# Fetching 30 of 32 tiles of the last network's second pass during its slot update

### What does this kernel compute?

```python
h = gelu(concat([x, slot_mean]) @ w1 + b1)
alpha = softmax over the top 8 of 64 of (h @ w2 + b2) / (abs(tau) + 0.1)   # 4096 x 64
si = (alpha.T @ x) / alpha.sum                                               # 64 x 1024
S_new = GRU(si, S)                     # Wih, Whh: 3072 x 1024
S_comm = attention among the 64 slots  # wq, wk, wv
y = layernorm(S_new + S_comm) * ln_g + ln_b
out = (alpha @ (y @ wvp + bvp)) @ wo + bo        # plus the network's input
```

### Which lines change?

Each of the 32 tiles gets a place of its own for the second pass, but for the last two. Tiles 0 to 7 stay in `xt`; 8 to 19 go to the three `Wih` buffers, 20 and 21 to the `wq`/`wk` half of `W[0]`, 22 to 25 to `wv`, 26 to 29 to `wvp`; 30 and 31 go to `xt[0]` and `xt[1]` once the stores of tiles 0 and 1 have landed. A group is read when the product that reads those weights last has ended. The loads of the norm's factors (`flngc`, `flnbc`) stand between the third and the fourth group. Loads count on one semaphore for each group, stores on one for all but the first two. A constant row of ones, read only by the first of the two networks, moves from a buffer of the whole kernel into that network's own.

```diff
         if not first:
-            e_y = [ev(f"y{i}", range(i, 32, 8), 16) for i in range(8)]
-            e_st = [ev(f"st{i}", range(i, 32, 8), 16) for i in range(8)]
+            groups = [range(0, 4), range(4, 8), range(8, 12), range(12, 16),
+                      range(16, 20), range(20, 22), range(22, 26),
+                      range(26, 30), range(30, 31), range(31, 32)]
+            e_y = [ev(f"y{i}", g, 16) for i, g in enumerate(groups)]
+            grp = {t: i for i, g in enumerate(groups) for t in g}
+            fl = [w[:].rearrange("p a b -> p (a b)") for w in (*W[1:4], wv_, wvp_)]
+            f4 = [[w[:, 2048 * i:2048 * (i + 1)].bitcast(F32) for i in range(4)]
+                  for w in fl]
+            xs = (xt + f4[0] + f4[1] + f4[2]
+                  + [w0[:, 4096 + 2048 * i:6144 + 2048 * i].bitcast(F32)
+                     for i in range(2)] + f4[3] + f4[4] + xt[0:2])
+            e_s01 = [ev(f"s2_{i}", [i], 16) for i in range(2)]
+            e_st = ev("st0", range(2, 32), 16)
...
             for g in range(32):
                 p2v.wait_ge(a, (g, 1))
-                e_st[g % 8].inc(a.dma_start(out=x_out[g * 128:(g + 1) * 128, :],
-                                            in_=xt[g % 8]), g)
+                ins = a.dma_start(out=x_out[g * 128:(g + 1) * 128, :], in_=xs[g])
+                (e_s01[g] if g < 2 else e_st).inc(ins, g)
...
-                e_y[g % 8].wait_ge(v, g)
+                e_y[grp[g]].wait_ge(v, groups[grp[g]][-1])
...
-                    x = xt[g % 8][:, h * 512:(h + 1) * 512]
+                    x = xs[g][:, h * 512:(h + 1) * 512]
...
-            for g in range(8):
-                if first:
-                    break
-                if g < 4:
-                    d_["LN"].wait_ge(s_, ("LN", 28 + g))
-                ldy(g)
-            mvv.wait_ge(s_, "Sn")
-            for i, (dst, src) in enumerate(((lng, "flngc"), (lnb, "flnbc"))):
-                e_w["ln"].inc(s_.dma_start(out=dst, in_=dram[src][:, :]), i)
             if first:
+                ldln()
                 return
-            for g in range(8, 32):
-                ldy(g)
-            for i in range(8):
-                e_st[i].wait_ge(s_, 24 + i)
+            d_["LN"].wait_ge(s_, ("LN", 31))
+            ldy(groups[0])
+            ldy(groups[1])
+            for k in range(2):
+                mp.wait_ge(s_, ("gi", 2 * k + 1))
+                ldy(groups[2 + k])
+            mp.wait_ge(s_, ("gi", 5))
+            ldln()
+            ldy(groups[4])
+            mp.wait_ge(s_, "k")
+            ldy(groups[5])
+            mp.wait_ge(s_, "v1")
+            ldy(groups[6])
+            mp.wait_ge(s_, "sv")
+            ldy(groups[7])
+            for g in (30, 31):
+                e_s01[g - 30].wait_ge(s_, g - 30)
+                ldy(groups[g - 22])
+            e_st.wait_ge(s_, 31)
```

More of the change, by code:

```diff
@@ L255, in build @@
     onesb = sb("onesb_s", (128, 72), BF16)
-    onesf = sb("onesf_s", (128, 144), F32)
     cvals = sb("cvals_s", (128, 8), F32)
@@ L270, in f @@
                              (maskB, "maskB"),
-                             (onesb, "onesb"), (onesf, "onesf"),
+                             (onesb, "onesb"),
                              (cvals, "cvals")):
@@ L715, in emit_ffn @@
             tau = fsb("tau", (1, 4), F32)
+            onesf = fsb("onesf", (1, 128), F32)
             hst = [aT[:, 2048 + i * 1024:3072 + i * 1024].bitcast(F32)
@@ L843, in pe @@
                 pre_v.wait_ge(t, "tau")
-                pre_p.inc(t.matmul(psL[:, 0:1], onesf[0:1, 0:128], tau[0:1, 2:3],
+                pre_p.inc(t.matmul(psL[:, 0:1], onesf[:], tau[0:1, 2:3],
                                    start=True, stop=True), "sm")
@@ L1343, in sp @@
                 e_0["b"].inc(s_.dma_start(out=tau[0:1, 0:1], in_=dram["ftau"][:, :]), 2)
-                e_0["b"].inc(s_.dma_start(out=bst[0:1, 0, 0, 0:1],
-                                          in_=dram["ftau"][:, :]), 3)
+                e_0["b"].inc(s_.dma_start(out=onesf[:], in_=dram["onesf"][0:1, 0:128]),
+                             3)
             for g in range(4):
@@ L1382, in sp, with ldy, ldln @@
             e_w["ca"].inc(s_.dma_start(out=S0f, in_=dram["fslot"][:, :]), 4)
[L1384 to L1388, removed]
-            for g in range(8):
-                if first:
-                    break
-                if g < 4:
-                    d_["LN"].wait_ge(s_, ("LN", 28 + g))
-                ldy(g)
-            mvv.wait_ge(s_, "Sn")
-            for i, (dst, src) in enumerate(((lng, "flngc"), (lnb, "flnbc"))):
-                e_w["ln"].inc(s_.dma_start(out=dst, in_=dram[src][:, :]), i)
+            def ldy(gs):
+                for g in gs:
+                    e_y[grp[g]].inc(s_.dma_start(
+                        out=xs[g], in_=x_in[g * 128:(g + 1) * 128, :]), g)
+            def ldln():
+                mvv.wait_ge(s_, "Sn")
+                for i, (dst, src) in enumerate(((lng, "flngc"), (lnb, "flnbc"))):
+                    e_w["ln"].inc(s_.dma_start(out=dst, in_=dram[src][:, :]), i)
             if first:
+                ldln()
                 return
-            for g in range(8, 32):
-                ldy(g)
-            for i in range(8):
-                e_st[i].wait_ge(s_, 24 + i)
+            d_["LN"].wait_ge(s_, ("LN", 31))
[17 more added lines that the diff above has]
+            e_st.wait_ge(s_, 31)
         blk.tensor(pe)
```

### What did one profiled run look like?

One profiled execution on the slowest core, in us unless ns is written; L12 is line 12 of the kernel. 1 busy time (PEld: TensorE's weight loads), 2 busy tenths in 40 slices (PEclk: granted clock), 3 DMA queues, 4 the chain that ended last, 5 costly groups with the idle time before them and its releaser, 6 DMA issues.

```text
span 2415.7 us, 43084 instructions; the slowest of 8 cores (2402.4 to 2415.7 us)
## 1 busy us (share of the span) xinstructions
PE 1770.4 (73%) x14656; PEld 995.9 (41%) x14810; DVE 1473.1 (61%) x2438; ACT 1022.7 (42%) x1560; POOL 843.9 (35%) x709
## 2 busy tenths in 40 slices
PE   4979999898556753577888878877888787567653
PEld 2434444444333321344554545544555555233310
DVE  4355747553265544677777777777777766367443
ACT  0057575757243411244445444444445454245200
POOL 1000000000121102367666666667666676311000
PEclk9989999998779875689999999999999999789765
DMA  9313323122499974301222111211221200399559
GB/s 205 60 36 99 112 80 119 67 71 88 108 218 212 207 123 108 122 19 45 71 71 71 62 57 50 71 62 53 71 71 62 71 27 27 106 226 225 129 159 328
DMA packets 92726, 251.72 MB, mean 104 GB/s; under 512 B 13249, under 2 KB 21569, under 8 KB 92516
## 3 DMA queue, kind: packets, MB, share of 16 engines
q1 hardware_dynamic: 52020, 179.06, 22.8%
q0 software_dynamic: 35888, 53.13, 14.9%
q10 hardware_dynamic: 4608, 16.78, 1.9%
HBM read 234.17 MB, written 67.90 MB: 125 GB/s over the span
## 4 chain that ended last, share of the span: by engine, by line
PE 50%; DVE 18%; issue 10%; DMA 8%; ACT 8%; POOL 4%; DVEq 1%; SPq 0%; ACTq 0%; POOLq 0%
PE bF L1794 9%; PE aF L412 6%; PE bF L1908 5%; PE aF L430 4%; ACT Wslot L487 3%; PE aO L445 3%; PE aS L464 3%; PE bF L1732 2%; PE bF L1804 2%; DMA out<-xout 2%; PE f_F L896 2%; PE bF L1780 2%; DVE b_Pb L2223 2%; ACT hfeat L2011 1%; DVE b_khf L2202 1%
## 5 line engine op out<-in xcount | busy, mean ns | idle before, releaser
L487 ACT ACTIVATE Wslot<-aS,cvals_s 128x1024 bf16<-128x1024 f32 (+3 forms) x384 | 327.2, 900 | 174.8 <-PE aS L464 174.0
L1697 POOL TENSOR_TENSOR xout<-b_m,b_hf 128x1024 bf16<-128x1024 bf16 x128 | 269.6, 2123 | 150.6 <-DVE b_m L2167 110.2
L1794 PE MATMUL bF<-xout,Wslot 128*128 128x256 bf16 x2048 | 252.2, 283 | 23.5 <-DVE xin L2136 10.0
L1794 PEld LDWEIGHTS bF<-xout,Wslot 128*128 128x128 bf16 x2048 | 202.2, 101 | 74.2 <-issue 43.0
L618 POOL TENSOR_SCALAR ave<-amv 128x1 f32<-128x1 f32 x32 | 8.3, 260 | 455.1 <-DVE amv L500 455.1
L2167 DVE TENSOR_TENSOR b_m<-bB,b_xx 128x1024 bf16<-128x1024 f32 x128 | 155.5, 1216 | 12.9 <-POOL xout L1697 8.8
L464 PE MATMUL aS<-aQf,aKf 64*128 64x512 bf16 (+3 forms) x768 | 131.9, 339 | 26.6 <-ACT Wslot L487 20.1
L445 PE MATMUL aO<-aVaug,Wslot 128*128 128x65 bf16 x2304 | 129.3, 198 | 25.3 <-DVE Wslot L552 24.8
L1908 PE MATMUL bF<-Wslot,b_ygT 128*128 128x512 bf16 x481 | 119.0, 390 | 16.4 <-DVE htok L2255 15.0
L445 PEld LDWEIGHTS aO<-aVaug,Wslot 128*128 128x128 bf16 x2304 | 91.1, 100 | 81.2 <-issue 69.5
L2011 ACT ACTIVATE hfeat<-bF 128x512 bf16<-128x512 f32 x128 | 76.0, 594 | 96.9 <-PE bF L1794 96.3
(11 more groups left out here) (302 smaller groups left out, 3857.3 us busy)
## 6 DMA issues: line engine op xcount, KB each, us to landing
xin<-x1d SPq DMA_DIRECT2D x64, 512.0 KB, 8.4
xin<-x3d SPq DMA_DIRECT2D x48, 512.0 KB, 9.1
xin<-x SPq DMA_DIRECT2D x32, 512.0 KB, 4.6
xout<-x SPq DMA_DIRECT2D x32, 512.0 KB, 4.4
x1d<-xout SPq DMA_DIRECT2D x32, 512.0 KB, 2.9
x2d<-xin SPq DMA_DIRECT2D x32, 512.0 KB, 5.5
xin<-x2d SPq DMA_DIRECT2D x32, 512.0 KB, 4.1
x3d<-xin SPq DMA_DIRECT2D x32, 512.0 KB, 3.0
```

What stands on the lines that cost most here:

```text
L487: e_ex.inc(a.activation(Pk[:, :, qo:512], psS[i % 2][:, :, 0:512 - qo], AF.Exp, bias=cvals[:, 1:2], scale=0.125), s)
L1697: return eng.tensor_tensor(dst, mm[:].rearrange("p (a o q) -> p a o q", a=2, o=2), hf[n % 2][:, 2 * s:2 * s + 2, :].unsqueeze(1).broadcast_to(
L1794: mm = t.matmul(ps[:, o * 256:(o + 1) * 256], w[:, dc, oc * 128:(oc + 1) * 128], mixb[:, sl, dc, :], start=(dc == 0), stop=(dc == NDC - 1))
```

### How fast was the old version?

| | us |
|---|---|
| median of three runs | 2416.51 (2414.18 to 2422.39) |
| profiled execution | 2417.27 |
| its span on the slowest core, core 6 | 2415.7 |
| spans of the eight cores | 2402.4 to 2415.7 |
| last network: first load of x3d | 2096.6 |
| slot update: sum of the slots' input complete, first product with Wih | 2266.0, 2269.3 |
| second pass: first add, start of the last add | 2323.5, 2409.6 |

### Did it help?

The edit saved 1.7% of the run time.

The changed kernel takes 0.9826 of the time of the kernel before (95% interval 0.9804 to 0.9847), which makes 2374.5 us against 2416.55, 42 us less; 2379 us was forecast, with the range 2366 to 2392. The plain median of the four timed runs, 2412.64 us, says little, because in two of them one die ran at a lower clock (2451.38 and 2447.17 us), so the ratio goes by the other two (2378.1 and 2376.35 us) and two further runs (2374.08 and 2372.54 us). The profiled run took 2378.1 us, its slowest core, core 3, 2376.6 us.

A forecast was written before the change was run, and what follows sets the result against it. The second pass was taken as bound by its transfers; moving 22 of 24 loads into the slot update would cut it from 92 to about 55 us, 37 us less, giving 2379 us, between 2366 and 2392.

The forecast's parts named there:

- What bounds the pass: Last network's second pass, 92 us: bound by transfers, 29.4 MB at about 320 GB/s, with the 16 DMA engines full.
- The sum of the new pass, 55 us: Second pass after the change: stores 45.9 us, two to three loads 4 us, 1.3 us before, some 3 us last landing.
- VectorE would not take over: Second pass: VectorE needs 32 x 1.29 = 41 us, less than the transfers of 50 us.
- The update would not grow: Slot update: norm's factors, now behind 16 tiles instead of 8, still come with 8 us or more of slack.
- The way to the other side: Second pass: 32 stores at 2.9 us need 93 us, factors 8 us late, so 2425 us; chance of slower 0.02.

### Why was the prediction right?

**The main cause.** Before the change the second pass was as long as its transfers: 29.4 MB in 92.2 us, with the 16 DMA engines at a share of 0.97. The change moves 10.4 MB of reads (12.58 MB before, 2.18 after) into the slot update, where in three successive stretches the DMA engines were busy for 0.50, 0.11 and 0.01 of their time, and the pass shrinks to 53.9 us. That is 38.3 of the 39.1 us between the two profiled spans. It is shown and not only argued: with all 22 tiles in their new places but read after the update, the kernel took 0.9991 of the time of the kernel before (0.997 to 1.0012), and with 14 of them read late 0.9906 (0.987 to 0.9942), against 0.9826 for the change. The whole chip agrees: the passes of its eight cores have a median of 91.6 us before, 88.1 with the 22 tiles late and 54.2 with the change.

**What bounds the pass.** The prediction said the transfers, from a DMA share of 1.02 beside a VectorE that was busy for 8.3 us of 20. Right. It did not name a rival that gives the same 92 us: the ring of eight buffers before the change, in which a load waits for the store of eight tiles earlier, 23 us for a store and a load to land. Those landing times of 10 to 13 us are mostly queueing: a lone store landed in 2.9 us, and with about half of the stores left out most landed in 2.6. As the main cause the ring fell: with every tile in its new place, no ring, and the 22 tiles read late, the kernel took 0.9991 of the time before. The passes were 3 to 4 us shorter so, which is the most that the ring can claim of the 38 us.

**The sum of the new pass, 55 us.** Measured 53.9; that it came so close is partly luck. The stores were put at 45.9 us of all engines and took 84.8% of a 55 us stretch, 46.6. The loads left over were put at two to three tiles and 4 us; they were 2.18 MB, four tiles, and 11.8%, 6.5 us: the two that wait for the first stores, and about two of the four issued last in the update, which were not in when the pass began. The 3 us for a last landing were counted on top of the transfers, but lie within them: stores and loads together took 53.1 us of the 53.9. So two terms were off, by some 3 us each, in opposite directions. The forecast of 37 us less compares with 38.3 us in the pass, 39.1 in the profiled spans and 42 in the ratio of the runs; the profiled run of the changed kernel was the slowest of the four behind that ratio.

**VectorE would not take over,** because its adds, put at 41 us, are shorter than the transfers. Right, though the busy share hides it: in the changed pass VectorE is busy for 20.00 us of 20, yet without any products and adds the stretch from the first store to the end was 53.5 us against 52.6. The stores lag behind the adds: the last one issued lands 15.5 us later. With 15 of the 32 stores left out that shrank to 3.1 us, and the pass to 41.6 us, set by VectorE's 38 us of adds and that last landing.

**The update would not grow,** because the load that it still waits for, that of the norm's factors, would come in time behind 16 tiles, with 8 us or more to spare. Right. From the first step behind the slots' sum to the first add it took 57.5 us before (2266.03 to 2323.48) and 56.6 after (2266.12 to 2322.67), although the DMA engines were at 0.99 and 1.03 in two of its stretches. The factors landed by some 2298.7 us and were wanted at 2309.0; the product that uses them followed VectorE's own work by 0.17 us in both traces.

**The way to the other side,** stores alone at the 2.9 us of a lone store, did not come about: 32 stores took 46.6 us of all engines, 1.46 each. The 2.9 us run from the issue of a store to its landing; in a full queue the landings follow each other faster than that.

### What carries over to other kernels?

When a stretch is as long as its bytes, look for an earlier stretch in which the DMA engines idle and for memory whose contents are no longer needed there: each tile moved was worth its transfer time, some 1.8 us here (24 loads took 43.7 us of all engines in the pass before; the pass gave back 38.3 us for 10.4 MB, about 20 tiles). A place for every tile instead of a ring of eight, with the reads left in the same stretch, was worth 3 to 4 us of the pass and nothing that the time of the kernel showed. An engine at 100% of a stretch is not yet its limit: ask what is still running after its last instruction, and whether the end moves when its work is left out. The landing times of 10 to 13 us in the full queue were the length of the queue and not a latency to hide: the same store landed in 2.6 us when about half of the stores were left out.

### What did the runs show of the hardware that was not expected?

The rate at a full DMA share was not one number. In the changed kernel, from 2310 to 2380 us in 40 slices, core 3 and its neighbour core 2, then cores 5 and 4 (GB/s in each slice; every core counts from the start of its own span):

```profile
core 3 of [0, 1, 2, 3, 4, 5, 6, 7], span 2376.6 us
...
GB/s 68 5 5 9 84 204 316 239 410 410 405 335 222 375 391 414 393 363 353 351 353 351 342 353 344 351 349 360 346 358 360 389 421 428 417 417 171 14 0 0
```

```profile
core 2 of [0, 1, 2, 3, 4, 5, 6, 7], span 2367.2 us
...
GB/s 410 361 112 407 316 260 407 389 405 421 417 353 225 297 316 407 403 363 342 351 356 351 344 353 349 356 349 358 346 349 358 131 2 0 0 0 0 0 0 0
```

```profile
core 5 of [0, 1, 2, 3, 4, 5, 6, 7], span 2372.1 us
...
GB/s 0 14 30 279 398 377 143 407 389 126 274 400 414 412 349 356 351 349 358 342 356 346 344 349 358 353 379 419 419 421 419 421 417 424 211 0 0 0 0 0
```

```profile
core 4 of [0, 1, 2, 3, 4, 5, 6, 7], span 2358.4 us
...
GB/s 265 349 393 426 398 405 421 417 389 211 419 349 414 412 339 351 361 346 358 356 358 346 342 353 358 346 119 0 0 0 0 0 0 0 0 0 0 0 0 0
```

For over 20 us each core holds about 350 GB/s while its neighbour stores too. When core 2 stops, in the 32nd slice, core 3 rises to 417 to 428; when core 4 stops, in the 27th, core 5 rises to 419 to 424. The DMA share reads 1.03 at either rate (352 GB/s from 2330 to 2350 us, 421 from 2366 to 2371), so a full share does not say that the engines could go no faster. The Trainium skill, HBM Reference, Specifications (TRN2), says that the two cores of a pair share a memory domain, about 358 GB/s each with both streaming, and that a core alone measures about 425; these rows agree in the long stretch and behind the neighbour's end, with 350 and 420. They do not agree ahead of it: in the 10th and 11th slice cores 3 and 2 move 410 and 421, then 405 and 417 GB/s at once, the latter with stores alone on both cores, and cores 5 and 4 both move 414 and then 412 in the 13th and 14th, just before both fall to about 350 in the same slice. So a storing neighbour alone does not set the lower rate, and what makes both cores of a pair fall together stays open. It is not the adds: with the second pass's products and adds left out, the slowest core moved 366 GB/s from 2330 to 2350 us. No run shifted one core's pass against its neighbour's, so the sharing is read from the times at which the rates change, which line up within a slice, and not tested by itself.
